# A graph, attention and experts layer on one core: VectorE's and TensorE's parts laid at other steps, and aggregates put in order by ScalarE

## The diff under test

- **VectorE.** `ahead` is split: `ahead` (indices, `dst_hot`, `select` of quarters 0, 1, 2) now stands before the pair, at pairs 4 and 7; `behind` (`select` of quarter 3, `coefs`, `rel_hot`, `keeps`) after it, at pairs 0, 2, 5, 7. In the blocks `hidden_low`, `o_add`, `row_aggr`, `rows_norm` and the `tail_moments` of the mix also move from behind their pair to before it. The parts of `mixing` get other pairs.
- **TensorE.** `second` goes from steps 9 and 10 to 7 and 8, `third` from 14, 15, 16, 17 to 13, 14, 15, 15, `coef_mm` from 2 to 3, the mix from (5, 11, 14, 22, 25, 26, 31) to (3, 10, 11, 21, 25, 30, 31).
- **Aggregates.** `at_in` has one place in place of two; ScalarE copies it into `agg` with the basis index outermost (`agg_order`, at step 14 of the iteration before `combine`), so PE's weights are contiguous. SP loads the next tile when ScalarE has copied.
- ScalarE's and SP's calls for the mix move with PE's.

```diff
-THIRD, THIRD_END = (14, 15, 16, 17), (13, 14, 15, 15)
+THIRD = (13, 14, 15, 15)
...
-        at_in = ffn(2 * 8 * C).rearrange("p (u h g n) -> p u h g n", u=2, h=KH, g=8)
+        at_in = ffn(8 * C).rearrange("p (h g n) -> p h g n", h=KH, g=8)
+        agg = ffn(8 * C).rearrange("p (h b n) -> p h b n", h=KH, b=BASES)
...
-                wait_apart(sp, "b_mm", LEAD + SUP * b + j - 1)
+                wait_apart(sp, "b_agg", LEAD + SUP * b + j)
...
-                    if prep and i == 0 and k == 8:
-                        load_agg(b, 1, s[2])
-                    if prep and i in (1, 2) and k == 13:
-                        load_agg(b, i + 1, s[2])
+                    if prep and i + 1 in COMB[:-1] and k == 15:
+                        load_agg(b, COMB.index(i + 1) + 1, s[2])
...
+            def agg_order(b, j):
+                act.wait_ge(sem("at_in"), 128 * (SUP * b + j + 1))
+                act.wait_ge(sem("b_mm"), LEAD + SUP * b + j)
+                for h in range(KH):
+                    last = act.copy(agg[:, h, :, :].rearrange("p b (g n) -> p b g n", g=8),
+                                    at_in[:, h, :, :].rearrange("p g (n b) -> p b g n", b=BASES))
+                last.then_inc(sem("b_agg"), 1)
...
-                    if mixed and m == 12:
+                    if mixed and m == 8:
                         mix_turned_msg(n)
...
             def ahead(it, p, u):
+                if p == 4:
+                    indices(it + 2, u + 2)
+                    dst_hot(it + 1)
+                    select(it + 1, 0)
+                if p == 7:
+                    select(it + 1, 1)
+                    select(it + 1, 2)
+            def behind(it, p):
                 if p == 0:
                     select(it, 3)
-                    indices(it + 2, u + 2)
-                if p == 1:
+                if p == 2:
                     coefs(it + 1)
-                    dst_hot(it + 1)
-                if p == 3:
-                    select(it + 1, 0)
-                if p == 4:
+                if p == 5:
                     rel_hot(it + 2)
-                if p == 5:
-                    select(it + 1, 1)
                 if p == 7:
-                    select(it + 1, 2)
...
-            MIX = (0, 2, 3, 3, 3, 7, 8, 13)
+            MIX = (0, 4, 5, 1, 3, 5, 7, 14)
...
-            MIX = (5, 11, 14, 22, 25, 26, 31)
+            MIX = (3, 10, 11, 21, 25, 30, 31)
...
-                            if r in (9, 10):
-                                second(fed, e, r - 9)
+                            if r in (7, 8):
+                                second(fed, e, r - 7)
```

More of the change, by code:

```diff
@@ L608, in mix_it @@
                         load_shift(n, tile)
-                    if half == 1 and k == 13:
+                    if half == 1 and k == 15:
                         load_hidden(n + 1, nxt)
@@ L661, in _ @@
                     keep_steps(it, k)
-                if k == 11:
+                if k == 13:
                     next_types(it)
@@ L1407, in _ @@
                         m1_q(t - 1)
+                    ahead(it, p, it % SETS)
                     pair(it, p)
-                    ahead(it, p, it % SETS)
+                    behind(it, p)
                     if t is not None:
@@ L1562, in _ @@
                     for p in range(UN // 2):
+                        if half == 0 and p == MIX[0] and n > 0:
+                            tail_moments(n - 1)
+                        ahead(it, p, it % SETS)
                         pair(it, p)
-                        ahead(it, p, it % SETS)
+                        behind(it, p)
                         mixing(n, half * (UN // 2) + p, MIX, n > 0, n, False)
@@ L1677, in block_its @@
                         mix_turn(n)
+                    if mixed and m == MIX[0]:
+                        tail_moments(n - 1)
+                    if it0 is not None:
+                        ahead(it0 + i, p, (FIRST + i) % SETS)
+                    if prep and i - 1 in COMB and p == 0:
+                        row_aggr(COMB.index(i - 1))
+                    if prep and i in TURN and p in (5, 6):
+                        rows_norm(b, 2 * TURN.index(i) + p - 5)
+                    if fed is not None:
+                        for e in range(EXPERTS):
+                            if at == EXP_AT // 2 * e + 2:
+                                hidden_low(fed, e)
+                            if at == EXP_AT // 2 * e + 7:
+                                o_add(fed, e, (0, 1))
+                            if at == EXP_AT // 2 * e + (8 if e < EXPERTS - 1 else 7):
+                                o_add(fed, e, (2, 3))
                     if it0 is not None:
@@ L1684, in block_its @@
                     if it0 is not None:
-                        ahead(it0 + i, p, (FIRST + i) % SETS)
-                    if fed is not None and at == 4:
+                        behind(it0 + i, p)
+                    if fed is not None and at == 2:
                         o_begin(fed)
@@ L1717, in block_its @@
                             router_weights(b)
[L1718 to L1725, removed]
             block_its(FIRST, 0, None, True, True)
```

62 lines of the change are left out of this document (28 added, 34 removed).

## The program it belongs to

```python
xn = _layernorm(x)
# graph part: 200000 edges, 32 relations made from 8 bases
weight = einsum('rb,bio->rio', w_comp, bases)
msg = einsum('ni,rio->nro', xn, weight)[src, rel_type] * norm
gnn = relu(segment_sum(msg, dst, num_segments=6250))
# mix: linear attention over all nodes with 8 heads, then two layers
mix = xn + layernorm(relu(concat(xn, layernorm(attention(xn) @ Wm)) @ W1) @ W2)
x = x + gnn + mix
# experts: 8 experts of three layers, weighted by one softmax for each node
w = softmax(_layernorm(x) @ Wr + br)
y = relu(bn(relu(bn(xn2 @ W1[e])) @ W2[e])) @ Wo[e] + bo[e]      # xn2 = _layernorm(x)
x = x + sum over e of w[:, e] * y[e]
```

## The kernel as it stood

| | |
|---|---|
| runs shown | 3840.26, 3841.39, 3855.31 us; median 3841.39 |
| the profiled execution | 3841.05 us, of which the span of its instructions is 3839.3 |
| busy, of the span | PE 83%, DVE 60%, ACT 21%, POOL 54% |
| stage of 17 iterations | 233 to 706.4 us |
| 18 iterations: plain, mix, block 0 | 706.4 to 1155.6 us |
| blocks 1 to 11 (88 iterations) | 1155.6 to 3593.4 us |
| the two blocks without steps | 3593.4 to 3839.3 us |

### Its profile

One profiled execution on the slowest core, in us unless ns is written; L12 is line 12 of the kernel. 1 busy time (PEld: TensorE's weight loads), 2 busy tenths in 40 slices (PEclk: granted clock), 3 DMA queues, 4 the chain that ended last, 5 costly groups with the idle time before them and its releaser, 6 DMA issues.

```text
span 3839.3 us, 70457 instructions
## 1 busy us (share of the span) xinstructions
PE 3178.4 (83%) x18282; PEld 2813.3 (73%) x18282; DVE 2316.3 (60%) x6228; ACT 817.1 (21%) x1575; POOL 2067.5 (54%) x2825
## 2 busy tenths in 40 slices
PE   0169988566779989899999989899898989989987
PEld 0057777455778878788888878788787878878775
DVE  4746665555566666666666676666667665656522
ACT  0023322000002222212222222222222222222233
POOL 0056666566565665656566666666666656655100
PEclk9999999777889999999999999999999999999999
DMA  6378888666768787787878788787878878777622
GB/s 189 127 218 277 289 280 270 184 191 195 237 201 243 231 244 238 237 253 224 258 225 246 237 257 240 220 258 228 254 226 255 245 223 260 225 237 230 188 95 81
DMA packets 647506, 865.58 MB, mean 225 GB/s; under 512 B 63831, under 2 KB 524197, under 8 KB 646816
## 3 DMA queue, kind: packets, MB, share of 16 engines
q1 hardware_dynamic: 511092, 550.00, 46.1%
q0 software_dynamic: 95776, 262.27, 23.8%
q10 hardware_dynamic: 40140, 47.81, 3.8%
HBM read 552.23 MB, written 316.84 MB: 226 GB/s over the span
## 4 chain that ended last, share of the span: by engine, by line
PE 45%; DVE 12%; issue 11%; DVEq 1%; another core or an unknown queue 1%; ACT 0%; ACTq 0%
PE PS L1736 45%; DVE steps L1354 5%; DVE steps L1311 1%; DVE feed L1664 1%; DVE steps L1299 1%; PE PS L1806 1%; DVE lst L1466 0%; DVE h_low L1043 0%; DVE lnr L1043 0%; DVEq L1350 0%; DVE feed L1043 0%; ACT feed L961 0%; DVE feed L1497 0%; DVE lmv L1468 0%
## 5 line engine op out<-in xcount | busy, mean ns | idle before, releaser
L772 POOL DMA_INDIRECT steps<-normed_nodes,steps x1968 | 1947.9, 990 | 1159.5 <-issue 481.2
L1354 DVE SCALAR_TENSOR_TENSOR steps<-steps,PS 128x256 f32<-128x256 f32 x1968 | 942.8, 479 | 1156.2 <-PE PS L1736 748.7
L1736 PE MATMUL PS<-steps 128*128 128x128 f32 x7872 | 1236.5, 295 | 383.5 <-DVE steps L1354 223.3
L1736 PEld LDWEIGHTS PS<-steps 128*128 128x128 f32 x7872 | 1109.9, 204 | 483.2 <-issue 272.9
L961 ACT ACTIVATE feed<-PS,bnc 128x512 f32<-128x512 f32 x416 | 321.9, 774 | 779.3 <-PE PS L1736 502.3
L1736 PE MATMUL PS<-bases_s,feed 128*128 128x256 f32 x1664 | 454.4, 418 | 0.0
L1736 PEld LDWEIGHTS PS<-bases_s,feed 128*128 128x128 f32 x1664 | 420.9, 334 | 9.8
L1311 DVE TENSOR_TENSOR steps<-steps 128x512 f32<-128x512 f32 x495 | 339.0, 685 | 0.0
L1736 PE MATMUL PS<-w_one,feed 128*128 128x256 f32 (+1 forms) x1028 | 311.8, 431 | 5.1 <-issue 5.1
L960 ACT ACTIVATE h_high<-PS,bnc 128x512 fp32r<-128x512 f32 x208 | 161.7, 777 | 524.2 <-PE PS L1736 395.6
L1736 PE MATMUL PS<-h_high,split_in 128*128 128x512 f32 x832 | 258.7, 434 | 13.8 <-ACT feed L961 13.8
(11 more groups left out here) (214 smaller groups left out, 2885.4 us busy)
## 6 DMA issues: line engine op xcount, KB each, us to landing
step_sums<-steps SPq DMA_DIRECT2D x492, 512.0 KB
split_in<-expert_split SPq DMA_DIRECT2D x104, 1024.0 KB
feed<-step_sums SPq DMA_DIRECT2D x416, 128.0 KB
steps<-step_types SPq DMA_DIRECT2D x126, 256.0 KB
steps<-normed_nodes,steps POOLq DMA_INDIRECT x1968
mixbuf<-mix_hidden SPq DMA_DIRECT2D x53, 256.0 KB
w_zero<-in_L_ffn_Wo_dram SPq DMA_DIRECT2D x52, 256.0 KB
w_one<-in_L_ffn_Wo_dram SPq DMA_DIRECT2D x52, 256.0 KB
```

Of the source, the lines that this page charges most:

```text
L772: pool.indirect_dma_start(out=ring[:, k, :], out_offset=None, in_=xnD, in_offset=bass.IndirectOffsetOnAxis(ap=idxc[:, u, k:k + 1], axis=0) ...
L1354: dve.scalar_tensor_tensor(acc[:, k % ACCR, :], acc[:, (k - 1) % ACCR, :], keepc[:, k:k + 1], PS[:, a:a + C], ALU.mult, ALU.add).then_inc( ...
L1736: return pe.matmul(o, a, b, start=start, stop=stop)
```

## A guess before measuring

PE's waits from VectorE's order were taken to bound the loop, with POOL close behind. 3841 - 128 (blocks 1 to 11) - 15 (18 iterations) + 7 (blocks without steps) = 3705 us; own range 3655 to 3760, widened to 3815.

## On the chip

Change in run time: -2.7%.

The changed kernel takes 3742.15 us (median of 4 runs), the kernel before 3842.36 beside it: ratio 0.9727, interval 0.970 to 0.9754. On record stood 3705, between 3655 and 3815. Measured again as the fifth experiment, the same two kernels gave 0.980 (0.9774 to 0.9827). The runs were taken in four sets: this result, experiments 1 to 4, 5 to 8, and 9 to 12. The kernel before had medians of 3842, 3817, 3817 and 3850 us in them, so each experiment is given as its ratio to the kernel before in its own set. The changed kernel's ratio differs by 0.7% between the two sets that have it, so a difference of that size between two sets shows nothing by itself.

The account below looks back on a forecast made before the run.

Parts of the forecast that it names:

- The waits at steps 6 and 8: Blocks 1 to 11: VectorE's order makes PE wait there; the new order with coef_mm at 3 saves 8.8 us a block.
- The example: Iteration 3 of block 6: of 1.28 us PE lost ahead of steps 6 and 8, 0.14 would stay.
- The prediction's first rival: Half of the gain returns as new waits, perhaps at pairs 4 and 7: 3763 us, chance 0.24.
- Combine, 2.7 us a block: PE in the loop: contiguous weights cut eight combine matmuls from 1.90 to 1.73 us, 2.7 us a block.
- the check by pairs of iterations: Block time from the larger of PE and POOL in each pair of iterations: 209.3 us, or 212.4 with some issue.
- The sum for a block: PE in blocks 1 to 11: 221.6 - 8.8 - 2.7 = 210.1 us, taken as 210.
- POOL's limit: Loop: hold, hand-over and gathers take POOL 3.23 us a pair, 206.5 us a block, the lower bound.
- The 18 iterations: Plain and mix iterations: 27 us of PE's waits for VectorE go, 12 come back at the last mix layer, together -15.
- The blocks without steps: There second loses the eight combine matmuls that stood ahead of it while ScalarE made its input: +7 us.
- ScalarE's copies: Aggregates on ScalarE: 8 to 14 us a block, hidden in the gap after step 14, so cost taken as 0.
- ScalarE's queue (slower): Rival: the turned message's copy delays the second hidden in 44 even iterations; 3881 us at 4 us each, chance 0.10.
- The second, POOL sets the pace already: Rival: POOL already sets the pace, or combine gains nothing and waits only change place: 3835 us, chance 0.08.

Follow-up runs that it names:

- the fifth experiment: The changed kernel once more with no edit, against the kernel before: 0.980 (0.9774 to 0.9827).
- the first two experiments: VectorE's new order alone put into the kernel before: 1.0089; the changed kernel with VectorE's program of before, mix pairs included: 1.025. Both ratios to the kernel before.
- sixth: The changed kernel without POOL's hold from iteration 36 on: 1.0019 (1.000 to 1.0037) to the kernel before.
- ninth: The changed kernel with hold ahead of only three of four pairs of gathers in the loop: 0.9939 (0.9913 to 0.9965) to the kernel before.
- the eighth: The changed kernel with VectorE's and PE's mix places of before in the 8 mix-stage iterations alone: 0.9761 (0.9733 to 0.9789) to the kernel before.
- fourth: The changed kernel with ScalarE copying the aggregates unchanged, so PE's weights are strided again: 0.9797 (0.9767 to 0.9827) to the kernel before.

## Looking back

### Why the prediction came out as it did

- **The waits at steps 6 and 8: right, in mechanism and roughly in size.** 8.8 us a block were to go; by the waits of PE for VectorE (127.3 - 20.6)/11 = 9.7 went. They went as waits for VectorE, not all as time: all gaps of PE fell by only 5.5 us a block. The example itself did not go as worked out: I let pair 0 be done in time and followed pair 1. Pair 0 stands behind `o_add` and the rows' statistics there, and 1.30 us came back ahead of step 4, 2.1 us a block over the loop. The prediction's first rival named such waits at pairs 4 and 7; it came at pair 0.
- **Whose gain it is: left open by the prediction, settled by runs.** It costed VectorE's order and `coef_mm` as one term. VectorE's order alone loses 0.9%; PE's steps, the mix's places on PE, ScalarE and SP and the aggregates without it lose 2.5%. With VectorE's order and PE's steps it is -1.15%; with the mix's places too, but strided weights, -2.0%, in another set, so how much the mix's places carry is not shown. A part laid earlier on one engine is a wait at the head of the queue until the other engine's part is earlier too. That is shown by the rows of the first two experiments: 101 us of VectorE for `third`, 133 us of PE for `h_low`.
- **Combine, 2.7 us a block: right for the eight matmuls that it was read from, low for the loop, wrong as a term of this sum.** Eight matmuls take 1.72 us now, but all of the loop's went from 385.9 to 334.1, 4.7 us a block:

```profile
1727.61 1.89 PE L1758 MATMUL PS<-bases_s,feed 128*128 128x256 f32 x8
1729.33 0.61 PE L1758 MATMUL PS<-steps 128*128 128x128 f32 x4
```

```profile
L1758 PE MATMUL PS<-bases_s,feed 128*128 128x256 f32 x1408 | 334.1, 380 | 0.0
```

  In the order of before contiguous weights gain 1.2%, 10 us more than the matmuls' own 36. In the new order they gain nothing that the runs can tell. The term was added to VectorE's as if PE were the only limit, and only the check by pairs of iterations held against it.
- **The sum for a block: near, in part by luck.** On record PE was to save 8.8 us of waits and 2.7 of `combine`, 11.5 together. By the rows it saved 5.5 of gaps and 4.7 of `combine`, 10.2, and the block became 10.4 us shorter. One term was too large and the other too small.
- **POOL's limit: the step that kept the forecast near.** 206.5 us a block was POOL's pace by the rows, 210 was taken, 211.2 came. That POOL's pace binds after and did not before is shown three ways: the idle time ahead of `hold` (127.9 to 45.1, where under 40 was forecast), PE's wait for rows (none listed to 40.7 and 71.9), and the longer hold, which costs the changed kernel and not the one before. Hold itself the prediction counted only as POOL's time. That this time could be had by leaving hold out, the first theory of the sixth and ninth experiments, is wrong: without it both kernels lose, and with three quarters of it the changed kernel does.
- **The 18 iterations: one term mis-sized, the other not settled.** A third of PE's 80.7 us of waiting for VectorE was to go, 27. In the first profile 68.5 stayed, so 12 went; in the fifth run's profile of the same kernel 39.3 stayed, so 41 went:

```profile
PE PS L1758 <- DVE steps L1365: 39.3, 36, 4.6
```

  So the size of this gain is not known from one execution. PE's waits in the first profile, from the 18 iterations' start up to block 0:

```profile
PE PS L1758 <- issue: 38.8, 22, 4.5
PE PS L1758 <- DVE steps L1365: 38.4, 19, 10.5
PE PS L1758 <- ACT mixbuf L920: 11.6, 2, 8.6
PE PS L1758 <- ACT mixbuf L938: 8.8, 4, 6.0
```

  The new waits for ScalarE's rows were put at 12 for `L938` alone; with `L920` and block 0's part of both they are 11.6 + 8.8 + 5.9 + 2.7 = 29, and 28 in the fifth run. That term was too small in both. The net of +7.9 is uncertain itself: the fifth run took 446.0 us for the same stretch, 3 less than before.
- **The blocks without steps: the mechanism right, the sum incomplete.** PE's wait for ScalarE's hidden rows rose from 13.8 to 21.5 us, 7.7 for the 7 on record. But PE's own work fell from 208.0 to 205.2 us, and 2.1 us of waiting for `h_low` went, which the prediction had not counted there. Net +1.2.
- **ScalarE's copies: hidden, as taken, but longer.** 1.04 to 1.8 us each were on record, 2.08 it is, 16.6 us a block. PE's waits name no copy. By the Trainium skill ("SBUF — State Buffer", "Door 1: The DMA port swizzle") each access that crosses to a new 16-byte line pays a penalty. The trace agrees: the copy, which now does the strided reading, takes 2075 ns against 1044 for the plain copy of the same size.
- **Of the rivals**, the first, that half of the gain returns as new waits, came in part: VectorE's waits fell as forecast, but more than half of that returned in other waits, for rows above all, a cause that it did not name. The time does not choose between it and the forecast. 3742.15 lies in both of their ranges (3655 to 3760 and 3740 to 3800), and the 0.980 of the third set, 77 us of 3841, is the rival's 78 rather than the forecast's 136. ScalarE's queue (slower) did not come: the profile lists no wait of PE for `hidden` in the loop, and 8 us for the mix's rows, where 3.5 for each of 44 even iterations were needed. The second, POOL sets the pace already, holds after the change, not before it.

Four stages (the loop, the 18 iterations, the blocks without steps, the first 17) were off by +13, +23, -6 and +3 us against the first profile; together they make the 33 us between 3705 and the profiled execution (3738.44).

No variant tried is shown to beat the changed kernel: the eighth (0.9761) and fourth (0.9797) are not apart from it.

### What to carry to other kernels

When two engines wait for each other by queues written out by hand, price the parts of both together: an earlier place on one engine is worth nothing, or less, until the other's part is earlier too. Before adding up gains on one engine, work out the next limit from its own rows, and stop the sum there; two gains that each stand alone (here 1.2% and 2.0%) may make hardly more than the larger together (2.0% in one set, 2.7% in another). Idle time that an instruction makes on purpose is no slack until a run without it says so.

### What the runs showed of the hardware

Without hold a third of the pairs of gathers followed each other within 2.5 to 2.7 us, where 3.13 was the median with it (sixth run against fifth). The kernels became 2 to 3% slower, though rows came earlier and DMA's busy share did not rise (0.78 against 0.80). VectorE's waits of unknown release rose from 20 to 40 us to 104 in the changed kernel, and from 24 to 115 in the one before. What is late, and why, was not tried. A copy on ScalarE that reads every eighth word of 4 bytes takes 2.0 times the plain one, while PE's weight load of such words takes 1.75 times (334 against 191 to 193 ns). PE's clock was granted at 0.97 of 2.4 GHz in the loop before and after alike, so the gain is not the clock's.
